# Scores of two pairs, and attentions of two pairs, side by side in the same PSUM banks

### What is the reference?

```python
scale = 1.0 / math.sqrt(D_HEAD)
q = heads(x @ Wq + bq)
k = heads(x @ Wk + bk)
v = heads(x @ Wv + bv)
scores = jnp.einsum('bhqd,bhkd->bhqk', q, k) * scale
scores = jnp.where(mask[:, None] == 0, -jnp.inf, scores)
attn = jax.nn.softmax(scores, axis=-1)
out = jnp.einsum('bhqk,bhkd->bhqd', attn, v)
out = out.transpose(0, 2, 1, 3).reshape(b, s, D_MODEL)
...
x = _layernorm(x + (out @ Wo + bo), axis=-1)
```

### What was edited?

The scores of pairs 2 and 3, 4 and 5, 6 and 7 become one run each, in the left and the right half of the same four banks; the attentions of pairs 0 and 1, and of 2 and 3, become one run each, in the two halves of the same two banks. The first score or attention of a run waits for the banks, the second does not; VectorE and ScalarE begin to read a run when its last part is done. TURNS and the lists of all engines are put in a new order. What is computed stays the same.

```diff
@@ -104,7 +104,6 @@
         ps_s = pb("ps_s", [P, HC, D])
         ps_rest = pb("ps_rest", [P, BANKS, D])
         ps_p = [ps_rest[:, i, :] for i in range(BANKS)]
-        ps_scores = ps_s[:, :, :CH * NODES].rearrange("p r (c k) -> p r c k", c=CH)
 
         x_first_in = [sem(f"x_first_in{c}") for c in range(CH)]
         x_second_half_in = sem("x_second_half_in")
@@ -196,11 +195,25 @@
 
         TURNS = [
             ("q", 0), ("q", 1), ("q", 2), ("q", 3),
-            ("q", 4), ("q", 5), ("q", 6), ("q", 7), ("k", 4), ("k", 5), ("v", 0), ("k", 6), ("k", 7), ("a", 0),
-            ("a", 1), ("v", 1), ("o", 0), ("a", 2), ("a", 3), ("v", 2), ("o", 1), ("a", 4), ("a", 5), ("v", 3),
-            ("o", 2), ("a", 6), ("a", 7), ("v", 4), ("v", 5), ("a", 8), ("a", 9), ("o", 3), ("v", 6), ("a", 10),
-            ("a", 11), ("o", 4), ("v", 7), ("a", 12), ("a", 13), ("o", 5), ("a", 14), ("a", 15), ("o", 6),
-            ("o", 7), ("o", 8)]
+            ("q", 4), ("q", 5), ("q", 6), ("q", 7), ("k", 4), ("k", 5), ("v", 0), ("k", 6), ("k", 7), ("v", 1),
+            ("a", 0), ("a", 1), ("v", 2), ("v", 3), ("o", 0), ("o", 1), ("a", 2), ("a", 3), ("v", 4), ("o", 2),
+            ("a", 4), ("a", 5), ("v", 5), ("o", 3), ("a", 6), ("a", 7), ("v", 6), ("o", 4), ("v", 7), ("a", 8),
+            ("a", 9), ("o", 5), ("a", 10), ("a", 11), ("o", 6), ("o", 7), ("o", 8)]
+
+
+
+        SCORE_RUNS = [[0], [1], [2, 3], [4, 5], [6, 7]]
+        ATTENTION_RUNS = [[0, 1], [2, 3], [4], [5], [6], [7]]
+
+        def run_of(runs, p):
+            return next(i for i, run in enumerate(runs) if p in run)
+
+        def half_of_bank(runs, p):
+            i = runs[run_of(runs, p)].index(p)
+            return i * CH * NODES
+
+        def last_of_run(runs, p):
+            return runs[run_of(runs, p)][-1]
 
         def bank_of(job):
             return TURNS.index(job) % BANKS
@@ -211,12 +224,18 @@
 
         def attention_banks(p):
 
-            first, last = sorted(bank_of(("a", 2 * p + b)) for b in range(2))
+            first, last = sorted(bank_of(("a", 2 * run_of(ATTENTION_RUNS, p) + b)) for b in range(2))
             return first, last
 
         def attention_psum(p):
             first, last = attention_banks(p)
-            return ps_rest[:, first:last + 1:last - first, :CH * NODES].rearrange("p b (c q) -> p c b q", c=CH)
+            left = half_of_bank(ATTENTION_RUNS, p)
+            return ps_rest[:, first:last + 1:last - first, left:left + CH * NODES].rearrange(
+                "p b (c q) -> p c b q", c=CH)
+
+        def scores_psum(p):
+            left = half_of_bank(SCORE_RUNS, p)
+            return ps_s[:, :, left:left + CH * NODES].rearrange("p r (c k) -> p r c k", c=CH)
 
         def bank_free(pe, job):
 
@@ -227,7 +246,7 @@
             elif kind == "v":
                 pe.wait_ge(v_ready, n + 1)
             elif kind == "a":
-                pe.wait_ge(oT_lo_ready, n // 2 + 1)
+                pe.wait_ge(oT_lo_ready, ATTENTION_RUNS[n // 2][-1] + 1)
             else:
                 pe.wait_ge(y_ready, n + 1)
 
@@ -293,14 +312,12 @@
                              biasesT[i * DH + 2 * CH:i * DH + 3 * CH, :]).then_inc(bv_row_in, 16)
             sp.wait_ge(bv_row_in, 16 * HC)
             sp.dma_start(bv_rows[:], bv_row.partition_broadcast(P)).then_inc(bv_in, 16)
-            for i in range(0, 4):
+            for i in range(0, 6):
                 transpose_across(i)
             store(0)
-            transpose_across(4)
             store(1)
-            transpose_across(5)
+            transpose_across(6)
             store(2)
-            transpose_across(6)
             transpose_across(7)
             for i in range(3, 8):
                 store(i)
@@ -362,37 +379,36 @@
             pool.wait_ge(half_ready, 1)
             first_lo(0)
             first_lo(1)
-            for i in range(0, 3):
+            for i in range(0, 4):
                 add_output_bias(i)
             shift(0)
-            add_output_bias(3)
             shift(1)
+            add_output_bias(4)
+            add_output_bias(5)
             divide(0)
-            add_output_bias(4)
+            divide(1)
             shift(2)
-            divide(1)
-            add_output_bias(5)
+            add_output_bias(6)
+            add_output_bias(7)
             shift(3)
             divide(2)
-            add_output_bias(6)
             divide(3)
-            add_output_bias(7)
             shift(4)
+            shift(5)
+            divide(4)
+            divide(5)
             negate_mean(0)
+            negate_mean(1)
             inverse_deviation(0)
             scale_mean(0)
-            divide(4)
-            shift(5)
-            negate_mean(1)
             inverse_deviation(1)
             scale_mean(1)
-            divide(5)
             shift(6)
+            shift(7)
             negate_mean(2)
-            shift(7)
+            divide(6)
             inverse_deviation(2)
             scale_mean(2)
-            divide(6)
             divide(7)
             negate_mean(3)
             inverse_deviation(3)
@@ -455,9 +471,11 @@
                 nc.scalar.copy(probsT[p % 2], blocksT[p % 2]).then_inc(diagonal_ready, 1)
 
             def attention_hi(p):
-                act.wait_ge(attended, p + 1)
-
+                act.wait_ge(attended, last_of_run(ATTENTION_RUNS, p) + 1)
                 wait(act, projected, p - 1)
+                if p != ATTENTION_RUNS[run_of(ATTENTION_RUNS, p)][0]:
+
+                    act.wait_ge(oT_lo_ready, p)
                 nc.scalar.copy(oT_hi[:, p % 2], attention_psum(p)).then_inc(oT_hi_ready, 1)
 
             def sum_squares(p):
@@ -495,42 +513,41 @@
                 q_to_sbuf(0, i)
             for i in range(0, 4):
                 weight_hi("o", i)
-            q_to_sbuf(1, 0)
-            q_to_sbuf(1, 1)
+            for i in range(0, 3):
+                q_to_sbuf(1, i)
             exponential(0)
-            q_to_sbuf(1, 2)
             exponential(1)
             q_to_sbuf(1, 3)
+            k_to_sbuf(0)
             copy_diagonal(0)
-            k_to_sbuf(0)
+            k_to_sbuf(1)
             exponential(2)
-            k_to_sbuf(1)
             copy_diagonal(1)
             exponential(3)
             k_to_sbuf(2)
             k_to_sbuf(3)
+            copy_diagonal(2)
+            copy_diagonal(3)
             attention_hi(0)
-            copy_diagonal(2)
             attention_hi(1)
             exponential(4)
+            exponential(5)
+            copy_diagonal(4)
+            attention_hi(2)
+            copy_diagonal(5)
+            attention_hi(3)
             sum_squares(0)
-            copy_diagonal(3)
+            sum_squares(1)
             normalise(0)
-            attention_hi(2)
-            exponential(5)
-            sum_squares(1)
-            copy_diagonal(4)
             normalise(1)
-            attention_hi(3)
-            copy_diagonal(5)
+            attention_hi(4)
             exponential(6)
+            exponential(7)
             sum_squares(2)
-            exponential(7)
-            attention_hi(4)
+            attention_hi(5)
+            copy_diagonal(6)
             normalise(2)
-            copy_diagonal(6)
             sum_squares(3)
-            attention_hi(5)
             copy_diagonal(7)
             normalise(3)
             sum_squares(4)
@@ -595,10 +612,9 @@
                     dve.wait_ge(no_edge_ready, 1)
                 if p == 1:
                     dve.wait_ge(x_lo_ready, x_lo_count(1, CH - 1))
-                dve.wait_ge(scores_done, p + 1)
-
+                dve.wait_ge(scores_done, last_of_run(SCORE_RUNS, p) + 1)
                 wait(dve, blocksT_ready, p - SB + 1)
-                nc.vector.tensor_tensor(scores[p % SB].rearrange("p (r c) k -> p r c k", r=HC), ps_scores,
+                nc.vector.tensor_tensor(scores[p % SB].rearrange("p (r c) k -> p r c k", r=HC), scores_psum(p),
                                         no_edge[:, p, :].unsqueeze(1).unsqueeze(2).to_broadcast([P, HC, CH, NODES]),
                                         ALU.add).then_inc(scores_masked, 1)
 
@@ -680,55 +696,55 @@
             for i in range(0, 3):
                 weight_lo("o", i)
             mask_scores(0)
+            weight_lo("o", 3)
             find_max(0)
-            weight_lo("o", 3)
             mask_scores(1)
             find_max(1)
+            mask_scores(2)
             sum_rows(0)
-            mask_scores(2)
+            sum_rows(1)
             find_max(2)
             transpose_blocks(0)
-            sum_rows(1)
             mask_scores(3)
+            transpose_blocks(1)
             find_max(3)
-            transpose_blocks(1)
             sum_rows(2)
             v_to_sbuf(0)
             sum_rows(3)
             transpose_blocks(2)
-            attention_lo(0)
+            transpose_blocks(3)
             v_to_sbuf(1)
             mask_scores(4)
+            mask_scores(5)
             find_max(4)
+            attention_lo(0)
```

(64 more changed lines are left out.)

### What does the profiler show before the change?

One profiled execution on the slowest core, in us unless ns is written; L12 is line 12 of the kernel. 1 busy time (PEld: TensorE's weight loads), 2 busy tenths in 40 slices (PEclk: granted clock), 3 DMA queues, 4 the chain that ended last, 5 costly groups with the idle time before them and its releaser, 6 DMA issues.

```text
span 128.1 us, 3341 instructions; the slowest of 8 cores (127.0 to 128.1 us)
## 1 busy us (share of the span) xinstructions
PE 121.7 (95%) x1444; PEld 97.1 (76%) x1444; DVE 79.4 (62%) x108; ACT 54.5 (43%) x83; POOL 53.1 (41%) x61
## 2 busy tenths in 40 slices
PE   7989999999999999999999999999999999999930
PEld 2778888888778787888778787887887878778930
DVE  0427738649999894958027695995978554224352
ACT  4336726767212556161240092471834525244520
POOL 1500000002919999788400629369088530302140
PEclk9998888888888888888888888888888888888875
DMA  3779999999320002111002003205020231420203
GB/s 117 187 222 316 223 300 306 343 304 352 124 79 5 5 0 58 29 42 42 0 20 67 0 8 79 90 19 150 20 70 0 82 87 29 134 84 5 82 38 126
DMA packets 9039, 13.60 MB, mean 106 GB/s; under 512 B 1344, under 2 KB 3648, under 8 KB 9024
## 3 DMA queue, kind: packets, MB, share of 16 engines
q1 hardware_dynamic: 8880, 13.12, 34.4%
q10 hardware_dynamic: 144, 0.26, 0.5%
HBM read 9.18 MB, written 2.10 MB: 88 GB/s over the span
## 4 chain that ended last, share of the span: by engine, by line
PE 87%; DMA 5%; issue 2%; ACT 1%; POOL 1%; SPq 1%; POOLq 0%; DVE 0%; DVEq 0%
PE ps_rest L748 14%; PE ps_rest L749 13%; PE ps_rest L750 13%; PE ps_rest L878 7%; PE ps_rest L882 6%; PE ps_rest L879 6%; PE ps_s L843 6%; PE ps_rest L860 5%; DMA w_stage<-in_Wk 5%; PE ps_s L759 3%; PE ps_rest L759 2%; PE ps_rest L770 2%; PE ps_rest L766 2%; PE ps_s L770 2%; PE ps_s L766 2%
## 5 line engine op out<-in xcount | busy, mean ns | idle before, releaser
L336 POOL TENSOR_TENSOR resid<-resid,bo_rows 128x512 f32<-128x512 f32 x8 | 11.1, 1399 | 24.9 <-DMA resid<-in_x 24.9
L878 PE MATMUL ps_rest<-wo_hi,oT_hi 128*128 128x512 f32 (+1 forms) x36 | 14.9, 421 | 0.0
L320 POOL TENSOR_TENSOR x_raw<-x_raw,row_max 128x1024 f32<-128x1024 f32 x5 | 9.5, 1906 | 12.6 <-DVE row_max L607 12.6
L461 ACT CAST oT_hi<-ps_rest 128x512 fp32r<-128x512 f32 x8 | 4.7, 587 | 23.1 <-PE ps_rest L860 23.0
L879 PE MATMUL ps_rest<-wo_lo,oT_hi 128*128 128x512 f32 (+1 forms) x36 | 14.3, 404 | 0.0
L748 PE MATMUL ps_rest<-wv_hi,x_hi 128*128 128x512 f32 x32 | 14.3, 448 | 0.0
L749 PE MATMUL ps_rest<-wv_lo,x_hi 128*128 128x512 f32 x32 | 13.8, 433 | 0.0
L750 PE MATMUL ps_rest<-wv_hi,x_lo 128*128 128x512 f32 x32 | 13.8, 433 | 0.0
L590 DVE TENSOR_TENSOR v_sb<-ps_rest,bv_rows 128x512 f32<-128x512 f32 x8 | 5.4, 675 | 9.8 <-PE ps_rest L750 9.8
L634 DVE SCALAR_TENSOR_TENSOR resid<-ps_rest,resid 128x512 f32<-128x512 f32 x7 | 4.8, 691 | 9.7 <-PE ps_rest L882 9.7
L327 POOL TENSOR_TENSOR x_raw<-x_raw,row_inv 128x1024 f32<-128x1024 f32 x5 | 9.5, 1908 | 1.2 <-DVE row_inv L613 1.1
(11 more groups left out here) (91 smaller groups left out, 271.4 us busy)
## 6 DMA issues: line engine op xcount, KB each, us to landing
resid<-in_x SPq DMA_DIRECT2D x4, 512.0 KB, 10.2
w_stage<-w_stage SPq DMA_DIRECT2D x32, 64.0 KB, 2.0
x_raw<-in_xT SPq DMA_DIRECT2D x7, 256.0 KB, 8.6
out<-resid SPq DMA_DIRECT2D x7, 256.0 KB, 2.4
w_stage<-in_Wk SPq DMA_DIRECT2D x4, 256.0 KB, 8.1
w_stage<-in_Wv SPq DMA_DIRECT2D x4, 256.0 KB, 6.7
x_raw<-in_Wo SPq DMA_DIRECT2D x4, 256.0 KB, 7.4
w_stage<-in_Wq SPq DMA_DIRECT2D x3, 256.0 KB, 8.4
```

What stands on the lines that cost most here:

```text
L320: nc.gpsimd.tensor_tensor(scores[p % SB], scores[p % SB], row_max[:, p % SB, :].unsqueeze(2).to_broadcast([P, HEADS, NODES]), ALU.subtract ...
L336: nc.gpsimd.tensor_tensor(resid[:, p, :], resid[:, p, :], bo_rows[:], ALU.add).then_inc(resid_biased, 1)
L878: nc.tensor.matmul(bank, hi[:, c], w_hi["o"][:, c, cols], start=c == 0, stop=False)
```

### What were the times without the change?

| what | value |
|---|---|
| time, median of 2 runs | 130.48 us (129.94 to 131.02) |
| the profiled execution: time / span of its slowest core | 129.9 us / 128.1 us |
| spans of the eight cores | 127.0 to 128.1 us |
| mean granted TensorE clock, by core | 0.818 to 0.827 |
| TensorE matmul / weight load busy | 121.7 us (95%) / 97.1 us (76%) |
| VectorE / ScalarE / GpSimd busy | 79.4 / 54.5 / 53.1 us |
| chain that ended last, share of TensorE | 87% |
| the same, scores (L843) / attention (L860) | 6% / 5% |

### What was expected?

TensorE, busy 95% of the span, was taken to set the time. Four fewer small-tile stretches (13 to 9) at 0.23 us each take 0.9 us off its path, the rest staying: 129.5 us, range 128.5 to 130.8.

### Faster or slower?

Change in run time: +3.1%.

The changed kernel takes 134.17 us (median of 11 runs, 133.29 to 135.03) where the kernel before takes 129.94 us (median of 10): ratio 1.031, 95% interval 1.027 to 1.035, 4.2 us slower. Times are compared at the same mean granted TensorE clock, 0.82 in the slowest cores; some executions of the experiments ran with all cores at 0.99 (118.1 and 116.6 us for the kernel before, on the two chips of the experiments), and where such a time is given, the clock stands with it.

A forecast was written before the change was run, and what follows sets the result against it.

The forecast's parts named there:

- between two small-tile jobs that stand next to each other nothing is lost: TensorE, adjacent jobs of small tiles: no loss between them, 0.89 us from start to start.
- the sum: TensorE's path: 0.11 us into and 0.12 out of each small-tile stretch, 13 stretches become 9, 4 x 0.23 = 0.9 us goes.
- The clock: TensorE in stretches of products: granted clock, 8 tenths, might sink a little as gaps close; called a smaller danger.
- The saving: TensorE's changes of shape: 0.23 us for each of four small-tile stretches fewer, 0.9 us in all.
- The new waits: TensorE at the joined attentions and following outputs: probabilities of pairs 1 and 3 ready some microseconds ahead, evictions covered.
- the tightest spot: Bank of output 4, which waits for residual 3: about 2 us to spare.
- two jobs of values: Between the double attention job and the outputs: two values' products, 6.3 us, cover the double job's evictions.
- The strongest way to be slower: New order of VectorE and GpSimd holds back banks in two or three places, about 1 us each: about 132 us.

### Why was the prediction wrong?

The prediction was 129.5 us (128.5 to 130.8), with 0.04 for slower by over 2%. Measured were 134.17 us against 129.94.

**The main cause.** TensorE ran out of instructions. The change puts four jobs of small tiles (scores and attentions, 64 products each) in a row, twice: 256 pairs of weight load and product, each 13 ns. In both stretches every core stops in the middle of a job for 1.3 to 2.2 us, while a packet of 16 KB of its instructions comes in. With 64 products repeated 30 us earlier and nothing else altered, the stops moved by 63 and 64 products; with a score and an attention of the kernel before issued four times each, the same kind of stop showed there; with both stretches cut into halves by one job of full products, the stops were gone and the time fell from 134.17 us to 130.5 and 130.6. In the profile of the slowest core the two stops are 3.95 us and the half clock behind one of them 1.25, against 1.24 saved: 3.96 us more from the first score to the last products.

**The step that failed** was "between two small-tile jobs that stand next to each other nothing is lost": the sum charged 0.23 us for going into and out of an unbroken stretch of small tiles, and nothing inside it. It was read off two jobs, 1.7 us of small tiles, and carried over to four, 3.4 us. The supply of instructions was no term of the sum, though the page showed 11 packets of instructions, and the rate at which TensorE uses them (one pair every 13 ns in small tiles, one every 260 ns in full ones) could be read from the same rows. The two stops cost 3.95 us in the slowest core and 2.82 us in the least hit ones.

**The clock.** The prediction feared that the granted clock might sink a little as gaps close. It fell behind gaps that opened: in four of eight cores one stop was followed by a stretch at 0.50, the 1.2 GHz level, in which full products started every 0.43 us instead of 0.26; in the kernel before no core has such a stretch between its first score and its last product. In the slowest core that cost 1.25 us. The Trainium skill, "TensorE: Matmul & The Clock Gate", section "Part 1: The HAM clock gate", describes a gate that activity opens and that falls back to half rate when the engine idles; the 0.50 after a stop agrees with it in kind. The length of the stop alone does not decide it here: the clock fell behind stops of 1.56, 1.80, 1.81 and 2.16 us and stayed at 0.81 behind twelve others of 1.26 to 1.84. Why was not tried.

**The saving** was right in kind: 0.23 us for each of four stretches fewer, 0.9 us, was forecast. In the two cores whose time was added up, the slowest and one without a stretch at 0.50, all savings together come to 1.1 to 1.2 us; what the 0.2 to 0.3 us above the forecast are was not looked for. It did not become a shorter time: with the stops gone, 11 stretches instead of 13 and the evictions put earlier, the kernel took 129.3 and 129.4 us beside 129.5 to 129.9, and 116.8 and 116.9 beside 116.6 at a clock of 0.99.

**The new waits** were judged rightly where the change put them: no wait at a bank or for probabilities shows in the changed kernel, neither at output 4, whose bank was called the tightest spot, nor at the first output, which two jobs of values were said to cover. They did cover it: with one of the two moved away, the first output waited 1.0 us.

**The strongest way to be slower** was told as banks held back by VectorE and GpSimd, 132 us. The direction came true, that mechanism did not.

### What carries over to other kernels?

Count instructions as a stream with a rate of its own: where an engine works through a whole 16 KB block of them faster than the next one comes (here, by estimate, 1.7 us against 3.5 to 4), it stops, whatever the semaphores say. So when small operations are put together to save changes of shape, keep a stretch clearly shorter than a block and put a long operation between: two jobs of 64 pairs in a row ran through at a granted clock of 0.82, but at 0.99, with a border behind 122 of the 128 products, they too had a stop of 0.8 to 1.9 us. An idle stretch called "issue" in the middle of a job, at the same instruction in all cores, is the sign of it (at the head of a job "issue" was a wait of the program here); repeat some instructions earlier and see whether it moves.

### What did the runs show of the hardware?

A block of instructions is about 127 pairs of small weight load and product (253 pairs lie between two stops, for two blocks; 384 pairs more were three packets more). The place where TensorE stops could be told beforehand to within 2 products for five stops: after 36 of 128 attention products and 112 of 128 score products with 64 products repeated earlier, after 187 and 201 of 256 with a job issued four times, and after the same 48 with only the first stretch broken. In the 16 stops of the changed kernel it takes 1.2 to 1.6 us from the landing of a packet to the next product, about as long again as the packet itself (0.9 to 1.3 us) or longer. A stop of 2.16 us inside steady work was followed by full products at half clock that cost another 1.25 us, so its price was more than half again the hole that the profile shows.
